# Two layer normalisations and the first bf16 piece of queries and keys move from GpSimd to ScalarE

**Profiler page.** How to read it: one execution, slowest core, us unless ns; L and a number is a source line. 1 busy time by engine, 2 the same in 40 slices (tenths; PEclk the granted TensorE clock), 3 DMA queues, 4 the chain that set the end, 5 groups by cost and what they waited for, 6 DMA issues and landing times. The chain is left out here.

```text
span 1190.1 us, 22919 instructions
## 1 busy us (share of the span) xinstructions
PE 1013.1 (85%) x7466; PEld 543.2 (46%) x7466; DVE 791.7 (67%) x2466; ACT 646.8 (54%) x1252; POOL 578.1 (49%) x670
## 2 busy tenths in 40 slices
PE   4878899999989898878788577777999899899797
PEld 2612279433434333323333244444889654445443
DVE  5597833678787888887765555765444477788641
ACT  1204732576667776656566344444444466677575
POOL 5276400337464655547677576743000155545564
PEclk8667999999999999988999787877999999999889
DMA  5853566733223232303324033233888644454321
GB/s 144 217 146 80 136 169 200 223 102 91 54 56 88 46 98 47 89 5 87 82 66 98 12 74 92 50 85 115 241 242 252 162 108 111 83 135 110 68 56 45
DMA packets 121864, 129.81 MB, mean 109 GB/s; under 512 B 13920, under 2 KB 104864, under 8 KB 121536
## 3 DMA queue, kind: packets, MB, share of 16 engines
q1 hardware_dynamic: 115184, 115.37, 37.4%
q0 software_dynamic: 6144, 12.60, 4.0%
q10 hardware_dynamic: 432, 0.52, 0.2%
HBM read 82.54 MB, written 52.35 MB: 113 GB/s over the span
## 5 line engine op out<-in xcount | busy, mean ns | idle before, releaser
L877 DVE TENSOR_REDUCE a_neg_max<-ps_banks 128x1 f32<-128x512 f32 x512 | 322.7, 681 | 74.5 <-PE ps_banks L590 66.4
L772 ACT ACTIVATE a_probs<-ps_banks 128x512 f32<-128x512 f32 x512 | 278.3, 599 | 143.1 <-PE ps_banks L583 138.4
L583 PE MATMUL ps_banks<-q_strip,k_strip 53*128 53x512 bf16 (+3 forms) x1024 | 281.0, 355 | 72.1 <-DVE a_neg_max L877 31.5
L590 PE MATMUL ps_banks<-k_strip,q_strip 51*128 51x512 bf16 (+3 forms) x1024 | 301.5, 363 | 24.5 <-DVE a_neg_max L883 11.8
L883 DVE CUSTOM_DVE_ANT_0 a_masked<-ps_banks,mask_wide 128x384 bf16<-128x384 f32 (+3 forms) x512 | 224.0, 487 | 90.3 <-PE ps_banks L590 74.6
L774 ACT ACTIVATE a_probs<-ps_banks 128x512 f32<-128x512 f32 x256 | 144.2, 600 | 81.2 <-PE ps_banks L541 72.1
L1067 POOL DMA_INDIRECT tokens<-made,at x96 | 93.6, 975 | 175.6 <-DMA made<-work 124.8
L583 PEld LDWEIGHTS ps_banks<-q_strip,k_strip 53*128 53x128 bf16 x1024 | 72.2, 95 | 161.9 <-issue 54.4
L624 PE MATMUL ps_banks<-a_probs,v_aug 128*32 128x512 f32 x1024 | 141.4, 625 | 0.5 <-ACT a_o_strip L779 0.2
L590 PEld LDWEIGHTS ps_banks<-k_strip,q_strip 51*128 51x128 bf16 x1024 | 74.4, 95 | 142.9 <-ACT a_probs L772 58.7
L2000 POOL DMA_INDIRECT sent<-xn,at x64 | 62.6, 978 | 54.7 <-DMA sent<-xn,at 24.4
(11 more groups left out here) (258 smaller groups left out, 1709.0 us busy)
## 6 DMA issues: line engine op xcount, KB each, us to landing
work<-in_pack SPq DMA_DIRECT2D x39, 450.0 KB, 3.5
q_rows<-a_q_parts SPq DMA_DIRECT2D x96, 128.0 KB
k_rows<-a_k_parts SPq DMA_DIRECT2D x96, 128.0 KB
q_strip<-q_rows SPq DMA_DIRECT2D x64, 192.0 KB
k_strip<-k_rows SPq DMA_DIRECT2D x64, 192.0 KB
work<-in_w SPq DMA_DIRECT2D x32, 256.0 KB, 3.1
sent<-in_zeros SPq DMA_DIRECT2D x14, 512.0 KB, 8.1
work<-sent SPq DMA_DIRECT2D x55, 128.0 KB, 3.3
```

Of the source, the lines that this page charges most:

```text
L583: mm = pe.matmul(sbank[:, at:at + hi - lo], k_now[rows(js, ROW_END), slot, kt * P:(kt + 1) * P], q_now[rows(js, ROW_END), slot, lo:hi], st ...
L590: mm = pe.matmul(mbank[:, at:at + hi - lo], q_next[rows(jm, ROW_SHIFT), slot, qt * P:(qt + 1) * P], k_next[rows(jm, ROW_SHIFT), slot, lo:h ...
L772: act.activation(probs[si // 4 % 2][:, si % 4, :], bank, ACT.Exp).then_inc(sems["probs"], 1)
L877: dve.tensor_reduce(neg_max[:, half, qt, hd:hd + 1], bank, AX.X, ALU.max, negate=True).then_inc(sems["max_out"], 1)
```

**Old kernel.**

- time, median of 3 runs: 1193.96 us (lowest 1189.53)
- the profiled execution, its span: 1191.96 us, 1190.1 us
- TensorE, VectorE, ScalarE, GpSimd busy: 85%, 67%, 54%, 49%
- 430 to 480 us (layer 0): TensorE, VectorE, ScalarE, GpSimd: 45.4, 38.8, 34.2, 26.2 us of 50
- 680 to 730 us (change of layer): the same: 36.4, 32.2, 23.5, 40.7 us of 50
- 830 to 930 us (experts of layer 1): GpSimd: 0 us of 100

**Computes.**

```python
def _layernorm(x, axis=-1, eps=1e-05):
    m = jnp.mean(x, axis=axis, keepdims=True)
    v = jnp.var(x, axis=axis, keepdims=True)
    return (x - m) / jnp.sqrt(v + eps)

# layer 0
xn = _layernorm(x)
y = concat(layernorm(xh + mha(xh), g1, be1), layernorm(xsh + mha(xsh), g2, be2))   # first normalisation
y_ff = relu(y @ w_ff1.T + b_ff1) @ w_ff2.T + b_ff2
s = layernorm(y + y_ff, g_ff, be_ff)                                               # second
g = _silu(_L0_ffn_ref(xn))
x = x + s * g
xn = _layernorm(x)                                                                 # third
# layer 1
x = x + _L1_attn_ref(xn) * _silu(_L1_ffn_ref(xn))
```

**Change tried.** For the second and the third normalisation GpSimd now also works out `offset = -mean * rstd` (one more small operation ahead of the deviation, one after it). ScalarE then writes `x * rstd + offset` for the four 128x128 tiles, where GpSimd wrote `(x - mean) * rstd`. A new step `ln2n` stands at place 27 ahead of `ln2`. For queries and keys ScalarE reads the PSUM bank twice, once into the fp32 buffer and once into the first bf16 piece, in place of GpSimd's cast. The waits that go with it are added.

```diff
-        27: [("ln2", -1), ("norm", 0, 2), ("gz", -1)], 29: [("mix", -1)], 31: [("store", -1)]},
+        27: [("ln2n", -1), ("ln2", -1), ("norm", 0, 2), ("gz", -1)], 29: [("mix", -1)], 31: [("store", -1)]},
...
@@ ScalarE, steps q and k
                             wait(act, sems["split"], n.at("split") - 1)
-                            act.activation(whole[name][:], ps_misc, ACT.Identity, bias=0.0 if causal else bqk[name][:, 0:1],
-                                           scale=SCALE if name == "q" else 1.0).then_inc(sems["misc_free"], 1)
+                            wait(act, sems[f"{name}_out"], n.at(f"{name}_out"))
+                            for dst in (whole[name][:], parts[name][:, 0, :]):
+                                op = act.activation(dst, ps_misc, ACT.Identity, bias=0.0 if causal else bqk[name][:, 0:1],
+                                                    scale=SCALE if name == "q" else 1.0)
+                            op.then_inc(sems["misc_free"], 1)
+                        if name == "ln3b":
+                            _, _, _, rstd, offset = norms["ln3a"]
+                            wait(act, sems["rstd"], n.at("rstd"))
+                            for t in range(QT):
+                                op = act.activation(xn2[:, QT * at + t, :], x2[:, t, :], ACT.Identity, bias=offset[:, t:t + 1], scale=rstd[:, t:t + 1])
+                            op.then_inc(sems["xn2"], 1)
+                        if name == "ln2n":
+                            _, _, _, rstd, offset = norms["fmom"]
+                            wait(act, sems["rstd"], n.at("rstd"))
+                            wait(act, sems["s"], n.at("s"))
+                            for t in range(QT):
+                                op = act.activation(t1[:, t, :], t0[:, t, :], ACT.Identity, bias=offset[:, t:t + 1], scale=rstd[:, t:t + 1])
+                            op.then_inc(sems["normed"], 1)
...
@@ GpSimd
                 def inverse_deviation(name):
-                    _, moments, veps, rstd = norms[name]
+                    _, moments, veps, rstd, offset = norms[name]
                     wait(pool, sems["moments"], n.at("moments") + 1)
-                    link(pool.tensor_scalar(veps[:], moments[:, :, 1], EPS, None, ALU.add))
-                    pool.tensor_tensor(rstd[:], veps[:], const["minus_half"][:, 0:rstd.shape[1]], ALU.pow).then_inc(sems["rstd"], 1)
+                    if name == "ln3a":
+                        wait(pool, sems["xn2"], n.at("xn2"))
+                    if name == "fmom":
+                        wait(pool, sems["normed"], n.at("normed"))
+                    if name != "pmom":
+                        pool.tensor_scalar(veps[:, rstd.shape[1]:], moments[:, :, 0], -1.0, None, ALU.mult)
+                    link(pool.tensor_scalar(veps[:, 0:rstd.shape[1]], moments[:, :, 1], EPS, None, ALU.add))
+                    op = pool.tensor_tensor(rstd[:], veps[:, 0:rstd.shape[1]], const["minus_half"][:, 0:rstd.shape[1]], ALU.pow)
+                    if name != "pmom":
+                        link(op)
+                        op = pool.tensor_tensor(offset[:], veps[:, rstd.shape[1]:], rstd[:], ALU.mult)
+                    op.then_inc(sems["rstd"], 1)
...
                             wait(pool, sems["misc_free"], n.at("misc_free") + 1)
-                            link(pool.tensor_copy(a[:, 0, :], full[:]))
+                            wait(pool, sems["split"], n.at("split"))
                             link(pool.tensor_tensor(r[:], full[:], a[:, 0, :], ALU.subtract))
...
                         if name == "ln2":
-                            _, moments, _, rstd = norms["fmom"]
-                            wait(pool, sems["rstd"], n.at("rstd"))
-                            for t in range(QT):
-                                op = pool.tensor_scalar(t1[:, t, :], t0[:, t, :], moments[:, t, 0:1], rstd[:, t:t + 1], ALU.subtract, ALU.mult)
-                            link(op)
+                            wait(pool, sems["normed"], n.at("normed"))
                             link(pool.tensor_tensor(t2[:], t1[:], bcast(g_ff), ALU.mult))
                             pool.tensor_tensor(s0_out[:], t2[:], bcast(be_ff), ALU.add).then_inc(sems["s"], 1)
-                        if name == "ln3b":
-                            _, moments, _, rstd = norms["ln3a"]
-                            wait(pool, sems["rstd"], n.at("rstd"))
-                            for t in range(QT):
-                                op = pool.tensor_scalar(xn2[:, QT * at + t, :], x2[:, t, :], moments[:, t, 0:1], rstd[:, t:t + 1], ALU.subtract, ALU.mult)
-                            op.then_inc(sems["xn2"], 1)
```

More of the change, by code:

```diff
@@ L155 @@
     **MISC[0], 12: [("gather", -1)], 16: [("fetch", 2, 0)], 17: [("yT", -1)], 18: [("ff1", -1, 0)], 19: [("ff1", -1, 1)], 20: [("ff1", -1, 2)], 21: [("ff1", -1, 3)],
-    27: [("ln2", -1), ("gz", -1)], 29: [], 30: [("mix", -1)],
+    27: [("ln2n", -1), ("ln2", -1), ("gz", -1)], 29: [], 30: [("mix", -1)],
 }
@@ L349, in adds @@
         "norm": {**both, "dve": 1}, "zTa": {}, "zT": both,
-        "q": {**both, "split": 1, "pool": 3, "q_out": 16 * PARTS}, "k": {**both, "split": 1, "pool": 3, "k_out": 16 * PARTS},
+        "q": {**both, "split": 1, "pool": 2, "q_out": 16 * PARTS}, "k": {**both, "split": 1, "pool": 2, "k_out": 16 * PARTS},
         "v": both, "z": both, "shift": {**both, "shift_in": 64}, "minus": {"dve": 1, "minus": 1},
@@ L353, in adds @@
         "proj": both, "pmom": {"dve": 1, **({"moments": 1, "rstd": 1, "pool": 1} if arg == 1 else {})},
-        "fmom": {"dve": 1, **({"moments": 1, "rstd": 1, "pool": 1} if arg == 1 else {})},
+        "fmom": {"dve": 1, **({"moments": 1, "rstd": 1, "pool": 2} if arg == 1 else {})},
         "ln1": {"pool": 3, "y": 1, "yb": 1}, "ff2a": {},
         "ff2": both,
-        "ln2": {"pool": 2, "s": 1}, "gather": {"rows": 16 * QT * (1 if layer == 0 else TOP)},
+        "ln2n": {"normed": 1}, "ln2": {"pool": 1, "s": 1}, "gather": {"rows": 16 * QT * (1 if layer == 0 else TOP)},
         "gate": {"gate_in": 1, "pool": 0 if layer == 0 else 1}, "tanh": {"gate_tanh": 1}, "gz": {"gate_out": 1},
@@ L361, in adds @@
         "tail_out": {"tail_out_in": 1, "tail_free": 1, "x2": 1, "x2_out": 16},
-        "ln3a": {"dve": 1, "moments": 1, "rstd": 1, "pool": 1}, "ln3b": {"xn2": 1},
+        "ln3a": {"dve": 1, "moments": 1, "rstd": 1, "pool": 2}, "ln3b": {"xn2": 1},
         "gates": {}, "rstd0": {}, "choose0": {}, "count0": {}, "scan0": {}, "slots0": {}, "weigh0": {}, "send0": {}, "wide": {}, "fold": both,
@@ L391, in attention @@
         sems = {k: ctx.enter_context(nc.semaphore(f"a_{k}")) for k in (
-            "z_in", "x_in", "scores", "probs", "summed", "taken", "misc", "misc_free", "split",
+            "z_in", "x_in", "scores", "probs", "summed", "taken", "misc", "misc_free", "split", "normed",
             "q_out", "k_out", "strips0", "strips1", "max_in", "max_out", "minus", "shift_in", "moments", "rstd",
@@ L424, in attention @@
         s1_out = resid
-        norms = {k: (sb(f"{k}_stats", [P, n, 6]), sb(f"{k}_moments", [P, n, 2]), sb(f"{k}_veps", [P, n]), sb(f"{k}_rstd", [P, n]))
+        norms = {k: (sb(f"{k}_stats", [P, n, 6]), sb(f"{k}_moments", [P, n, 2]), sb(f"{k}_veps", [P, 2 * n]), sb(f"{k}_rstd", [P, n]), sb(f"{k}_offset", [P, n]))
                  for k, n in (("pmom", 2 * QT), ("fmom", QT), ("ln3a", QT))}
@@ L844, in moments_of @@
                     v = src[:].rearrange("p t d -> p (t d)")
-                    stats, moments, _, _ = norms[name]
+                    stats, moments, *_ = norms[name]
                     for i in range(lo, hi):
@@ L930, in _ @@
                             wait(dve, sems["yb"], n.at("yb"))
+                            wait(dve, sems["normed"], n.at("normed"))
                             dve.tensor_tensor(t0[:], ps_misc.rearrange("p (t d) -> p t d", t=QT), yb[:],
@@ L1030, in _ @@
                         if name == "ln1":
-                            _, moments, _, rstd = norms["pmom"]
+                            _, moments, _, rstd, _ = norms["pmom"]
                             wait(pool, sems["rstd"], n.at("rstd"))
```

**Forecast.** TensorE, coupled to VectorE and ScalarE, was taken to bound mid-layer, with GpSimd busiest at the change of layer. Added work +10, new wait +15 and shorter GpSimd chain -10 summed to +15 us: 1209 us, range 1180 to 1238.

**Outcome.** New time over old: 1.0311, so slower.

The changed kernel took 1229.88 us (median; 1227.25 to 1232.33) against 1194.43 us before: a ratio of 1.0311 with a 95% interval of 1.027 to 1.0351. It is slower by about 35 us. One of the four runs of the kernel before took 4205.56 us and is left out of the ratio. The profiled execution took 1230.36 us, with a span of 1228.4 us.

What follows compares the result with a forecast made beforehand.

Steps and rivals of the forecast that it cites:

- a change within 2%: Whole kernel: time within 2% of the kernel before, given a chance of 0.60; slower by over 2% had 0.32.
- the wait of the third normalisation: Change of layer: ScalarE stands about 10 us for GpSimd's deviation, perhaps 5 new, at three batches: +15 us.
- the charge for ScalarE's added work: ScalarE, feeding the stream in order, gets 43 us more work; a quarter reaches the end: +10 us.
- The relief of GpSimd: Change of layer: GpSimd's chain to normalised tile and keys shortens 3 to 4 us in each of three batches: -10 us.
- The strongest case for the other side: GpSimd's queue bounds the change of layer; about 8 us relief in each of four batches comes whole: 1165 us.

**Why the prediction was wrong.**

The direction was right and the mechanism of the larger loss was named, but the size was off: 1209 us were forecast, with a change within 2% as the likeliest case, and 1229.88 were measured, inside the range of 1180 to 1238 but 3% above before. In the sum behind it the wait of the third normalisation (+15 us) was too small, the wait of the second was missing, and the charge for ScalarE's added work (+10) did not show. The main cause of the measured outcome is that ScalarE, which works in order, now stands for 48.5 us ahead of its tiles until GpSimd has the deviation and the offset, and the exponentials behind them stand with it. A batch has 32 places for such side steps. With the same work and the two steps of ScalarE moved to later places, 3 to 8 (5 in one batch) and 27 to 28, the kernel took 1183.04 us, 47 us less than with the change as it was made and 11 less than before.

**The wait of the third normalisation: found, but sized too small.** The forecast was that ScalarE would stand for about 10 us at three batches of the change of layer. It stood 10.1, 7.5 and 12.4 us there. But only 5 us of each were taken to be new, +15 us in all; the later transposes had waited for the same result before. With only this step moved, from place 3 to place 8 (5 in one batch), the wait fell from 31.8 to 0.6 us and the kernel took 1197.71 us, so its early place cost 32 us. And with nothing but the wait added to the kernel before, in front of an operation of 0.20 us, that kernel took 1212.09 us, 16 to 18 more. The step that failed is the one that let half of each stop pass as an old wait. Before the change TensorE had stood at those transposes for 7.5 us in all; after it ScalarE stood for 31.8, and TensorE with it (for 11.41 us at the first of the three stops).

**The wait of the second normalisation: left out of the sum.** The prediction has no term for it. In layer 0 ScalarE reached its new step just as VectorE ended the moments (401.66 and 401.63 us in one batch). So the whole of GpSimd's chain for them became a stop. The timeline of the changed kernel, GpSimd:

```profile
401.72 0.25 POOL L1022 TENSOR_SCALAR a_fmom_veps<-a_fmom_moments 128x4 f32<-128x4 f32 x1 [15.76 <-DVE a_fmom_moments L866]
402.03 0.23 POOL L1023 TENSOR_SCALAR a_fmom_veps<-a_fmom_moments 128x4 f32<-128x4 f32 x1
402.34 1.04 POOL L1024 TENSOR_TENSOR a_fmom_rstd<-a_fmom_veps,minus_half 128x4 f32<-128x4 f32 x1
403.46 0.48 POOL L1027 TENSOR_TENSOR a_fmom_offset<-a_fmom_veps,a_fmom_rstd 128x4 f32<-128x4 f32 x1
```

ScalarE beside it:

```profile
403.98 1.65 ACT L829 ACTIVATE work<-work,a_fmom_offset,a_fmom_rstd 128x128 f32<-128x128 f32 x4 [2.32 <-POOL a_fmom_offset L1027]
```

And TensorE:

```profile
406.16 0.57 PE L583 MATMUL ps_banks<-q_strip,k_strip 53*128 53x512 bf16 x1 [2.82 <-ACT a_probs L772]
```

From 401.72 to 403.94 us GpSimd worked on numbers of four columns; GpSimd itself had been idle for 15.76 us before. The stop of 2.32 us, with the 1.65 us of tiles behind it, lasted longer than TensorE could go on filling free score banks, and TensorE stood for 2.82 us. The next such stop, as long, falls into a stretch that took 65.0 us where it had taken 61.7 (from 418.29 to 483.25 us and from 407.32 to 468.98, between the same two of ScalarE's copies of the row maxima, one batch apart). With this step alone moved one place later that stretch took 62.2 us, and the changed kernel 1217.24 us, 12.6 us less.

**The added work on ScalarE: charged, but free.** A quarter of an estimated 43 us was to reach the end, +10 us. The operations took some 46 us by their groups, and ScalarE's busy time rose by 37.7, as neighbours overlap. A tile of 128x128 took 0.48 us and not the estimated 0.35 (four in a row 1.65): the scale as well as the bias is read from a column. The Trainium skill states this in "ScalarE: Activation LUTs", section "What ACT_TABLE_LOAD costs": 186 ns plus 0.833 ns per column, and some 93 ns for each such operand. That makes 479 ns for these tiles as an estimate from that page, and the trace has 479 to 486. Yet none of the work was seen in the time: with the bf16 pieces alone moved the kernel took 1193.05 us, within the noise of before. With all of the moved work and the waits nearly gone, a stretch of layer 0 took 319.2 us against 320.5 before, between the same copies. So added work in pieces of 0.6 to 1.65 us cost nothing here, where ScalarE is busy for 58% of the span; stops of 2 to 12 us did.

**The relief of GpSimd: there, about as large as put down.** 10 us were put down as a gain, as the chain to the normalised tile and the keys was to shorten by 3 to 4 us in each of three batches. From the start of the deviation to the end of the tiles at the change of layer it was 4.64 us before and 3.63 after, so the tiles themselves came only 1.0 us sooner; GpSimd was free for its next work 2.7 us sooner (1.94 us against 4.64). The gain shows in two stretches. The one up to the end of the experts of layer 1, which begins with the last batch that sends tokens, took 179.0 to 179.6 us in all four versions with the normalisations moved, wherever their steps stood, and 182.8 to 184.6 in the three without. The change of layer ahead of it took 214.3 and 216.2 us with the third normalisation's step later, against 221.5 before; how much of that is relief and how much the new place, no run tells. The strongest case for the other side in the prediction, 1165 us, asked for GpSimd's relief to come through whole. Even with the waits gone it did not: the kernel took 11 us less than before.

What stays open: the wait for the third normalisation's deviation alone, added to the kernel before, cost 13.4 us at the change of layer, where the changed kernel lost 20.7, and moving its step in the changed kernel gave back 28. The runs do not divide these differences among the wait itself, the relief that it hides and the clock that follows it.

**What to carry to other kernels.**

When an operation moves to an in-order engine that feeds the bottleneck, list the semaphores that this engine will newly wait for, and price each wait by when its producer is done, not by the operation's length. Here some 46 us of added operations cost nothing that could be measured, and taking most of the 48.5 us of added waiting away gave back 47. Put such an operation as late as its reader allows: the same code, one place later in one case and two to five in the other, turned 3% slower into 1% faster.

**What the runs showed of the hardware that was not expected.**

A short stop of TensorE was followed by a stretch at half its clock. Windows of the changed kernel around the two stops shown above (stretch: its length, then busy time and instructions of each engine, the granted clock, DMA):

```profile
core 0: us, PE busy (x) PEld busy (x) DVE busy (x) ACT busy (x) POOL busy (x), PEclk, DMA share, GB/s
400.00:403.30 3.30, 2.80 (x20) 0.94 (x20) 3.23 (x11) 1.66 (x4) 1.43 (x3) 1.00 0.00 0
403.30:406.20 2.90, 0.08 (x4) 0.04 (x2) 2.39 (x4) 2.22 (x6) 1.06 (x3) 1.00 0.02 6
406.20:409.00 2.80, 2.80 (x14) 0.45 (x16) 0.69 (x1) 1.35 (x3) 2.55 (x3) 0.51 0.00 0
409.00:412.00 3.00, 2.87 (x21) 0.61 (x18) 2.73 (x5) 2.27 (x5) 2.02 (x2) 0.89 0.00 0
...
568.00:572.00 4.00, 1.82 (x10) 0.30 (x10) 0.69 (x1) 3.57 (x8) 0.00 (x0) 0.50 0.00 0
```

Ahead of the first stop the granted clock was 1.00. After 2.82 us of standing it was 0.51 in the next 2.8 us, with TensorE busy all the while; after the second stop, of 11.41 us, it was 0.50. That is the lower of the two levels, 1.2 GHz in place of 2.4. Eight matmuls of probabilities took 1.93 us at 406.67 us where eight of the same shape had taken 1.07 at 400.82. The Trainium skill ("TensorE: Matmul & The Clock Gate", section "What's actually happening") says that the gate follows how busy TensorE has been of late; the trace agrees. The length of a stop alone did not settle it: in the kernel before, one of 2.44 us (up to 493.15 us) was followed by 0.61 in the next 2.5 us, and one of 2.24 us (up to 696.08) by 1.00. The lower clock may be why a stretch with one stop of 2.32 us on ScalarE became 3.3 us longer; no run separates the two. With both steps moved later the stop was gone there, and the granted clock stayed at 1.00 from 390 to 416 us.
